# A mixture of experts behind causal attention: one fixed tile of 160 slots per expert in place of a list of 128-slot tiles, and results written by token and rank instead of added up in memory

**Trace summary.** One profiled execution on the slowest core, in us unless ns is written; L12 is line 12 of the kernel. 1 busy time (PEld: TensorE's weight loads), 2 busy tenths in 40 slices (PEclk: granted clock), 3 DMA queues, 4 the chain that ended last, 5 costly groups with the idle time before them and its releaser, 6 DMA issues.

```text
span 444.9 us, 9328 instructions
## 1 busy us (share of the span) xinstructions
PE 351.3 (79%) x2226; PEld 240.2 (54%) x2226; DVE 278.1 (63%) x1080; ACT 171.2 (38%) x415; POOL 238.7 (54%) x194
## 2 busy tenths in 40 slices
PE   2799839986899998989989888799778778778600
PEld 1346425553545454444558677677677677667400
DVE  7883828997798877681226556565566465555526
ACT  1134015541474656667522334333333333333300
POOL 2779600000177766756003777777777778677710
PEclk9999659998899999999999999999999999999955
DMA  6036871990034932322563999999999999999997
GB/s 206 0 147 176 251 189 39 223 374 3 4 133 138 277 135 105 136 103 106 155 191 98 265 304 283 288 301 294 284 303 278 275 297 268 288 280 266 288 257 252
DMA packets 71471, 91.90 MB, mean 207 GB/s; under 512 B 8632, under 2 KB 61464, under 8 KB 71448
## 3 DMA queue, kind: packets, MB, share of 16 engines
q1 hardware_dynamic: 45272, 60.54, 43.7%
q0 software_dynamic: 16032, 22.29, 24.0%
q10 hardware_dynamic: 10144, 8.79, 6.1%
HBM read 58.92 MB, written 32.41 MB: 205 GB/s over the span
## 4 chain that ended last, share of the span: by engine, by line
PE 28%; DMA 27%; DVE 16%; issue 12%; POOL 12%; ACT 2%; SPq 1%; DVEq 1%; POOLq 1%; ACTq 0%
DMA y_acc<-att_raw,dst 19%; POOL y_acc L653 7%; PE ps L879 7%; PE ps L895 7%; PE ps L841 6%; DVE ps L1155 4%; DMA qz<-neg_lo 3%; DVE mx_low L1158 3%; DMA probs<-y_acc 3%; DMA qk_parts<-probs 2%; PE ps L924 2%; ACT att_raw L748 2%; POOL qk_rot L613 1%; PE ps L882 1%; PE ps L784 1%
## 5 line engine op out<-in xcount | busy, mean ns | idle before, releaser
L653 POOL DMA_INDIRECT y_acc<-att_raw,dst x90 | 139.7, 1553 | 76.0 <-ACT att_raw L748 47.3
L709 ACT ACTIVATE probs<-ps 128x512 f32<-128x512 f32 (+3 forms) x192 | 87.9, 493 | 90.2 <-PE ps L882 71.8
L628 POOL DMA_INDIRECT slots<-rows,slot_i x64 | 61.7, 965 | 96.8 <-ACT probs L709 83.7
L952 PE MATMUL ps<-att,tile_bufs 128*96 128x128 f32 x720 | 94.2, 273 | 3.3 <-DVE att L1226 2.5
L952 PEld LDWEIGHTS ps<-att,tile_bufs 128*96 128x96 f32 x720 | 87.4, 163 | 13.7 <-issue 6.9
L841 PE MATMUL ps<-kz,qz 128*128 128x512 f32 (+3 forms) x192 | 80.4, 440 | 7.0 <-DVE mx_low L1158 4.6
L959 PE MATMUL ps<-tile_bufs,hidden_sb 96*128 96x256 f32 x180 | 58.9, 409 | 32.7 <-DVE hidden_sb L1234 28.8
L1155 DVE CUSTOM_DVE_ANT_0 ps<-ps,mask_qk 128x128 f32<-128x128 f32 (+3 forms) x128 | 61.6, 505 | 27.7 <-PE ps L841 26.0
L879 PE MATMUL ps<-qz,kz 128*128 128x512 f32 (+3 forms) x192 | 69.1, 375 | 10.3 <-DMA qz<-neg_lo 9.7
L748 ACT ACTIVATE att_raw<-ps,w_slot 128x256 f32<-128x256 f32 x90 | 42.7, 475 | 85.7 <-DVE dst L1220 57.1
L841 PEld LDWEIGHTS ps<-kz,qz 128*128 128x128 f32 x192 | 39.1, 208 | 38.3 <-DVE mx_low L1158 17.5
(11 more groups left out here) (135 smaller groups left out, 307.1 us busy)
## 6 DMA issues: line engine op xcount, KB each, us to landing
tile_bufs<-w_gu SPq DMA_DIRECT2D x96, 192.0 KB, 4.6
tile_bufs<-slots SPq DMA_DIRECT2D x96, 160.0 KB, 4.5
tile_bufs<-w_down ACTq DMA_DIRECT2D x88, 96.0 KB, 3.9
y_acc<-zero SPq DMA_DIRECT2D x12, 384.0 KB, 3.8
qk_parts<-probs SPq DMA_DIRECT2D x4, 1024.0 KB, 6.8
qz<-qk_parts SPq DMA_DIRECT2D x16, 256.0 KB, 5.6
probs<-y_acc SPq DMA_DIRECT2D x3, 1024.0 KB, 8.8
kz<-qk_parts SPq DMA_DIRECT2D x8, 256.0 KB, 4.0
```

What stands on the lines that cost most here:

```text
L628: pool.indirect_dma_start(slots[:, :], bass.IndirectOffsetOnAxis(ap=slot_i[:, t, k:k + 1], axis=0), rows[:, t, :], None).then_inc(s_scat, 16)
L653: pool.indirect_dma_start(y_acc[u][:, :], bass.IndirectOffsetOnAxis(ap=dst[u][:, 0:1], axis=0), y_sb[u], None, compute_op=ALU.add).then_in ...
L709: act.activation(probs[:, s % P_SLOTS, j, lo:hi], ps[:, B_BANKS[n % len(B_BANKS)], lo:hi], ACT.Exp, scale=DK ** -0.5).then_inc(s_be, 1)
L952: last = pe.matmul(ps[0:I, 2 + b, w * P:(w + 1) * P], wgu[u][:, (2 * c + w) * I:(2 * c + w + 1) * I], xgT[b][:, c * P:(c + 1) * P], start= ...
```

**Starting point.**

- median of three runs: 447.67 us (445.33 to 447.72)
- the profiled execution: 446.8 us, span 444.9 us
- PE busy: 351.3 us (79%)
- DVE busy: 278.1 us (63%)
- POOL busy: 238.7 us (54%)
- ACT busy: 171.2 us (38%)
- DMA moved: 91.90 MB, mean 207 GB/s
- mean granted TensorE clock: 0.945 of full speed

**Task.**

```python
def _moe_forward(hidden_states, gate_weight, w_gate, w_up, w_down):
    x = hidden_states.reshape(-1, h)
    logits = x @ gate_weight.T
    scores = jax.nn.softmax(logits, axis=-1)
    topk_w, topk_idx = jax.lax.top_k(scores, K)          # K = 8 of 64
    topk_w = topk_w / jnp.sum(topk_w, axis=-1, keepdims=True)
    flat_ids = topk_idx.reshape(-1)
    sorted_tokens = jnp.repeat(x, K, axis=0)[jnp.argsort(flat_ids)]
    g = jax.lax.ragged_dot(sorted_tokens, w_gate, group_sizes)
    u = jax.lax.ragged_dot(sorted_tokens, w_up, group_sizes)
    out = jax.lax.ragged_dot(jax.nn.silu(g) * u, w_down, group_sizes)
    y = jnp.sum(out[inv].reshape(-1, K, h) * topk_w[:, :, None], axis=1)

x = x + attention(xn) + moe(xn)
```

**Modification.** The list of tiles is replaced by one tile of fixed place for every expert, in order, so that expert numbers and weight addresses are known when the kernel is built. A tile holds up to 160 slots: 128 as before, and a spare part of 32. The spare parts of four experts (a quad) share one 128-partition tile: it is transposed once, its columns are put behind the 128 of each expert for gate and up, and for down four matmuls with 32 stationary columns each fill one bank. What an expert has over 160 goes through a loop at the end, four tiles of 128 a turn. Weights are loaded for four experts at a time, into a ring of four quads. Each slot's row carries, in place of token number and weights, eight destinations (token times 8 plus rank); the result is written there, without weight and without addition, to `y_all` of 8192 rows, and rows beyond an expert's count go to trash rows behind it. The zeroing of `y_acc` is dropped. At the end the 8 results of each token are loaded and VectorE adds them up with their weights, in 64 steps of 128x256. The front stage and attention stay, but for the tables made beside it.

```diff
-TOK, EXP, WGT = D, D + 1, D + 1 + K
+EXP, DEST = D, D + K
+LROW = D + 2 * K
 W_ROW = DC * 2 * I + D
 MASKED = -1.0e30
 TAKEN = -3.0e38
 EPS = 1e-5
 LN_BATCHES = (0, 2, 5, NT)
 PAIRS = N * K
-U = 8
-FIRST = 2
-STEPS = -(-(PAIRS // P + E - 1 - FIRST) // U)
-MIN_STEPS = -(-(E - FIRST) // U)
-TILES = STEPS * U + U
-NY = 4
-QUARTERS = 4
+EG = 4
+QUADS = E // EG
+XT = P // EG
+CAP = P + XT
+RING = 4
+NB = 2 * EG
+LEFT_QUADS = 16
+LEFTS = EG * LEFT_QUADS
+Q_ROW = EG * W_ROW + (EG + 1) * LROW
...
-        y_acc = [dram(f"y_acc{j}", [N + P, D]) for j in range(NY)]
+        slots = dram("slots", [PAIRS + CAP, ROW])
+        y_all = dram("y_all", [PAIRS + (NB + 2) * P, D])
...
-            def zero_scratch():
-
-                for j in range(NY):
-                    for r in range(0, N + P, 3 * P):
-                        sp.dma_start(y_acc[j][r:r + 3 * P, :].rearrange("(p a) d -> p (a d)", a=3),
-                                     zero[:, :]).then_inc(s_zeroed, 16)
-                sp.dma_start(slots[PAIRS:PAIRS + P, :], zero[:, 0:ROW]).then_inc(s_zeroed, 16)
+            def zero_spare_slots():
+                for r in range(0, CAP, XT):
+                    sp.dma_start(slots[PAIRS + r:PAIRS + r + XT, :], zero[0:XT, :]).then_inc(s_zeroed, 16)
...
+            def load_weights(q):
+                b = q % RING
+                sp.dma_start(w_all[b][:, :, 0:DC * 2 * I],
+                             w_gu[q * EG:(q + 1) * EG].rearrange("a p i -> p a i")).then_inc(s_wt[b], 16)
+                sp.dma_start(w_all[b][0:I, :, DC * 2 * I:W_ROW],
+                             w_down[q * EG:(q + 1) * EG].rearrange("a i d -> i a d")).then_inc(s_wd[b], 16)
+
+            def load_rows(q):
+                b = q % RING
+                _, first = nc.values_load_multi_w_load_instructions(
+                    main_row[0:1, q * EG:(q + 1) * EG], engines=[mybir.EngineType.SP],
+                    min_val=0, max_val=PAIRS, skip_runtime_bounds_check_because=BOUNDED)
+                for j in range(EG):
+                    sp.dma_start(xg[b][:, j, :], slots[bass.ds(first[j], P), 0:LROW]).then_inc(s_xg[b], 16)
+                    sp.dma_start(xg[b][j * XT:(j + 1) * XT, EG, :],
+                                 slots[P:PAIRS + CAP, :][bass.ds(first[j], XT), 0:LROW]).then_inc(s_xg[b], 16)
+
+            sp.wait_ge(s_table, 2)
+            sp.wait_ge(s_zeroed, 16 * (CAP // XT))
+            sp.wait_ge(s_bp, HG * (last_step(BLOCKS.index((1, 1))) + 1))
+            load_weights(0)
+            load_weights(1)
             sp.wait_ge(s_scat, 16 * NT * K)
-            more = sp.value_load(steps_i[0:1, 0:1], min_val=MIN_STEPS - 1, max_val=STEPS - 1)
-
-            def numbers(turn):
-
+            load_rows(0)
+            load_rows(1)
+            sp.wait_ge(s_bp, HG * (last_step(BLOCKS.index((2, 1))) + 1))
+            for q in range(2, RING):
+                load_weights(q)
+                load_rows(q)
+            for q in range(RING, QUADS):
+                sp.wait_ge(s_T, EG * (q - RING + 1))
+                sp.wait_ge(s_xT2, q - RING + 1)
+                sp.wait_ge(s_meta, q - RING + 1)
+                load_rows(q)
+                sp.wait_ge(s_dx, q - RING + 1)
+                load_weights(q)
+
...
+            for t in range(NT):
+                sp.dma_start(y_in[t], y_all[0:PAIRS, :].rearrange("(t p k) d -> t p k d", p=P, k=K)[t]).then_inc(s_yl[t], 16)
+            for t in range(NT):
+                sp.wait_ge(s_sum, sums.index((t, K - 1)) + 1)
+                sp.dma_start(out.rearrange("(t p) d -> t p d", p=P)[t], x_sb[:, t, :]).then_inc(s_out, 16)
+            sp.wait_ge(s_out, 16 * NT)
...
-            pool.wait_ge(s_zeroed, 16 * (3 * NY + 1))
-
-            def add(n, u, before):
+
+            def write(n, u, dest):
 
                 pool.wait_ge(s_y, n + 1)
-                wait_turn(pool, s_add[u], 16 * before)
-                pool.sem_inc(s_turn, 1)
-                pool.indirect_dma_start(y_acc[u][:, :], bass.IndirectOffsetOnAxis(ap=dst[u][:, 0:1], axis=0),
-                                        y_sb[u], None, compute_op=ALU.add).then_inc(s_add[u], 16)
-
-            more = pool.value_load(steps_i[0:1, 0:1], min_val=MIN_STEPS - 1, max_val=STEPS - 1)
-
-            def step(s):
-                for u in range(FIRST, U + FIRST):
-                    add(s * U + u, u % NY, s * (U // NY) + u // NY)
-
-            for n in range(FIRST):
-                add(n, n, 0)
-            step(0)
-            with pool.Fori(1, STEPS) as s:
-                with pool.If(s <= more):
-                    step(s)
+                pool.indirect_dma_start(y_all[:, :], bass.IndirectOffsetOnAxis(ap=dest, axis=0),
+                                        y_sb[:, u, :], None).then_inc(s_wr[u], 16)
+
+            def write_spare(q):
+                pool.wait_ge(s_yx, q + 1)
+                pool.indirect_dma_start(y_all[:, :], bass.IndirectOffsetOnAxis(ap=dst[:, q % RING, EG:EG + 1], axis=0),
+                                        y_x[:, q % 2, :], None).then_inc(s_wrx[q % 2], 16)
+
+            for n in range(E):
+                q, j = divmod(n, EG)
+                pool.wait_ge(s_meta, q + 1)
+                write(n, n % NB, dst[:, q % RING, j:j + 1])
+                if j == 1 and q:
+                    write_spare(q - 1)
+            write_spare(QUADS - 1)
...
+            def result(n, u, b, written):
                 act.wait_ge(s_dn, n + 1)
-                act.wait_ge(s_meta, n + 1)
-                wait_turn(act, s_add[u], 16 * added)
-                act.activation(y_sb[u], ps[:, 4 + b, 0:D], ACT.Copy, scale=w_slot[u][:, 0:1]).then_inc(s_y, 1)
-
-            def step(s):
-                later = experts(s + 1)
-                for u in range(FIRST, U + FIRST):
-                    n = s * U + u
-                    tanh(n, u % 2)
-                    result(n - 1, (u - 1) % NY, (u - 1) % 2, s * (U // NY) + (u - 1) // NY)
-                    load_down(later[u - FIRST], u - FIRST)
-
-            tanh(0, 0)
-            for n in range(1, FIRST):
-                tanh(n, n)
-                result(n - 1, n - 1, n - 1, 0)
-            step(0)
-            with act.Fori(1, STEPS) as s:
-                with act.If(s <= more):
-                    step(s)
-            result(more * U + U + FIRST - 1, FIRST - 1, FIRST - 1, more * (U // NY) + U // NY)
+                wait_turn(act, s_wr[u], 16 * written)
+                act.activation(y_sb[:, u, :], ps[:, 4 + b, 0:D], ACT.Copy).then_inc(s_y, 1)
+
+            def spare_result(q):
+                act.wait_ge(s_dx, q + 1)
+                wait_turn(act, s_wrx[q % 2], 16 * (q // 2))
+                act.activation(y_x[:, q % 2, :], ps[:, 7, 0:D], ACT.Copy).then_inc(s_yx, 1)
+
+            act.wait_ge(s_ad, len(a_order))
+            for n in range(E):
+                tanh(n, n % 2)
+                if n:
+                    result(n - 1, (n - 1) % NB, (n - 1) % 2, (n - 1) // NB)
+                if n % EG == 1 and n > EG:
+                    spare_result(n // EG - 1)
+            result(E - 1, (E - 1) % NB, (E - 1) % 2, (E - 1) // NB)
+            spare_result(QUADS - 1)
...
+            def transpose_spare(q):
+                pe.wait_ge(s_xg[q % RING], 128 * (q // RING + 1))
+                wait_turn(pe, s_xTe2, q)
+                for c in range(DC):
+                    last = pe.transpose(ps[:, 6, c * P:(c + 1) * P], xg[q % RING][:, EG, c * P:(c + 1) * P], ident[:, :])
+                last.then_inc(s_xT2, 1)
+
+            def gate_up(n, b, w_of, xT, width=CAP):
                 pe.wait_ge(s_Te, n + 1)
-                pe.wait_ge(s_wt[u], 16 * turn + 16)
                 wait_turn(pe, s_h, n - 1)
                 for w in range(2):
                     for c in range(DC):
-                        last = pe.matmul(ps[0:I, 2 + b, w * P:(w + 1) * P], wgu[u][:, (2 * c + w) * I:(2 * c + w + 1) * I],
-                                         xgT[b][:, c * P:(c + 1) * P], start=(c == 0), stop=(c == DC - 1))
+                        last = pe.matmul(ps[0:I, 2 + b, w * CAP:w * CAP + width],
+                                         w_of[:, (2 * c + w) * I:(2 * c + w + 1) * I],
+                                         xT[:, c, 0:width], start=(c == 0), stop=(c == DC - 1))
                 last.then_inc(s_gu, 1)
 
-            def down(n, u, b, turn):
+            def down(n, u, b, w_of):
                 pe.wait_ge(s_h, n + 1)
-                pe.wait_ge(s_wd[u], 16 * turn + 16)
-                pe.matmul(ps[:, 4 + b, 0:D], hh[b], wdn[u], start=True, stop=True).then_inc(s_dn, 1)
-
-            def step(s):
-                for u in range(FIRST, U + FIRST):
-                    n = s * U + u
-                    gate_up(n, u % U, u % 2, s + u // U)
-                    transpose_rows(n + 2, (u + 2) % U, u % 2, s + (u + 2) // U)
-                    down(n - 1, (u - 1) % U, (u - 1) % 2, s + (u - 1) // U)
-                    wait_turn(pe, s_y, n - 1)
-
```

(248 more changed lines are left out.)

219 lines of the change are left out of this document (132 added, 87 removed).

**Forecast.** The prediction took the changed expert stage as bound by PE and DMA together; 235 us before it + 147 stage + 9 loop + 35 end = 426 us of span, with 2 us outside it 428 us, range 413 to 443.

**Outcome.** Run time went down by 6.6%.

The changed kernel takes 416.39 us (median of 10 runs, 413.96 to 419.28) against 446.63 us for the kernel before on the same chips (441.73 to 448.76, 10 runs). The ratio is 0.934, with a 95% interval of 0.930 to 0.938. The profiled execution after has a span of 413.6 us, 31.3 us less than before.

The account below looks back on a forecast made before the run.

Parts of the forecast that it names:

- the core of the forecast: Expert stage: 90 tiles at 2.1 us each become 64 experts at about 2.1 us each.
- 80 writes of about 965 ns: Expert stage: GpSimd issues 80 plain writes at 965 ns, not 1553 ns, and stays below TensorE's time.
- bound by transfers: Expert stage before the change: DMA full at share 1.11, 290 GB/s, with additions into memory holding results back.
- the slow case of 461 us: Writes keep 1553 ns plus 0.49 us idle, 164 us; two loop turns add 25 us; chance of slower 0.08.
- the expert stage, 147 us forecast: Fixed experts after the change: 133 us of TensorE work, with gaps 147 us, bound by PE and DMA together.
- 2.1 us of TensorE an expert: Expert stage: 1.69 us a tile, grown by wider gate, up and transposes and spare down matmuls; 133 us in all.
- 14 us of gaps: Expert stage: gaps put on top of 133 us of TensorE work, giving 147 us.
- The overlap that the forecast read for the spare parts: Expert stage: down matmuls with 32 stationary columns overlap four at a time, 384 of 512 ns in 42.0 us.
- The turn of the loop: 9 us forecast: Last loop, after the fixed experts: one turn is likely, costing some 9 us.
- The end: 35 us forecast: After the loop: 8.4 MB loaded in 29 us hiding most sums; with last write, sums and store 35 us, not 24.
- Attention was forecast within 2 us: Stage before the experts: attention's time should stay within 2 us of before.
- the 426 us of the forecast's sum: Whole span: 235 + 147 + 9 + 35 = 426 us, with 2 us outside it 428 us.

**Why the prediction was right, and which of its steps missed.**

**The main cause: 64 fixed tiles in place of 90, at a pace that did not worsen.** The expert stage fell from 188.8 us for 90 tiles (2.10 us each) to 128.8 us for 64 experts (2.01 us each), and 60.0 us is all that is won; 28.7 us are given back elsewhere (14.2 us in a turn of a loop for what is over 160 rows, 13.4 us at the end, 1.1 us ahead of the stage), which leaves the 31.3 us of the span. Cutting the kernel before to 66 of its 90 tiles, nothing else changed, took 49.4 us off (447.7 to 398.3 us); its stage fell by 47.9 us, 2.00 us for each tile left out, so the 26 tiles stand for some 52 of the 60.0 us. This was the core of the forecast, and it held.

**The plain writes made the wider tile affordable.** The forecast had GpSimd issue 80 writes of about 965 ns in place of 1553 ns, and so stay out of the way. They take 959 ns. With the additions put back into the changed kernel, the last result of the fixed experts is issued 22.1 us later after the stage's start; the whole kernel then takes 454.55 us, 38.2 us more than with writes and 1.4% more than before the change. The part of the 38.2 us that is not in the expert stage is a later end of attention (17.4 us in the profiled executions), which came with zeroing the destination. In the kernel before, the plain write alone gave 23.0 us. So neither part is the gain alone: the 64 wider tiles with additions are paced by GpSimd, which issued 22 additions in 40 us, 1.82 us each, and 1.25 of them an expert are 2.3 us. The Trainium skill, DMA: Bandwidth & Descriptors, section "Rules for kernel authors", says that nothing holds the bytes between an accumulating DMA's read and its write, so that one has to wait for the earlier one's semaphore. The trace of the kernel before has this wait: VectorE waited 58.7 us in all, in 57 waits from 240 to 415 us, for the addition that held the buffer. In the changed kernel every row is written once, and no such wait is left.

**What bound the stage before was named loosely.** The prediction said that the stage was bound by transfers, the DMA engines full at a share of 1.11, with the additions holding results back. The order of the two is the other way. In the kernel before, with plain writes of the same bytes, the pace went from 2.10 to 1.88 us a tile and the DMA share fell to 0.95. With eight buffers in place of four the pace went to 1.96 us, and only then did TensorE wait for loads. The additions' turns came first, the loads close behind. The stage was also read a little short: TensorE's last down matmul ends at 424.0 us, not 421, so it took 188.8 us and not 187. (And the slow case of 461 us counts the 2 us outside the span: its four terms make 459.)

**The step that missed most: the expert stage, 147 us forecast, 128.8 us measured.** The forecast had 2.1 us of TensorE an expert (133 us) and put 14 us of gaps on top, bound by PE and DMA together. The stage took 2.01 us an expert and there were next to no gaps: TensorE was busy for 40.00 of 40 us in the middle and 127.20 of 128.8 us in all. So the 14 us of gaps were a term without a wait behind it, and the 2.1 us were a little high too: they grew from 1.69 us of busy time a tile, read where TensorE was often interrupted, while a tile of 128 columns takes 0.87 + 0.22 + 0.43 = 1.52 us back to back (read in the changed kernel with gate and up at 128 columns). The wider gate and up add 0.22 us to that and the shared spare part 0.24 us, 1.98 us in all. DMA did not bind: with gate and up at 128 columns in place of 160 and the same transfers, the stage fell to 115.1 us and the kernel to 402.3 us, at 334 GB/s in place of 323. A DMA share of 1.05 was no bound here: SyncE, which loads into a ring of sixteen experts, spent 25.0 us waiting for TensorE to free a part of it. The overlap that the forecast read for the spare parts is there: four down matmuls with 32 stationary columns take 0.57 us together, where one with 128 takes 0.43 us. The Trainium skill, TensorEngine Tiling (Array Packing), section "Tiling Modes", has tiles that take weights and multiply independently of one another, and the 0.57 us agree with it.

**The turn of the loop: 9 us forecast, 14.2 us measured.** The forecast took four tiles at the stage's pace. In the loop they run one behind another: ScalarE takes a tile's result out before it starts the next tile's tanh, so each down matmul waits for the one before it, and then for its own tanh and products. The four start 1.97 us apart (368.90, 370.87, 372.83, 374.80 us), after 3.8 us in which the rows are transposed, taken out and worked up to the first down matmul, and with 4.5 us behind for the last result, its issue and its landing (2.40 us): 3.8 + 3 x 1.97 + 4.5 = 14.2 us.

**The end: 35 us forecast, 34.3 us measured, but for another reason.** The forecast had 29 us of loads with most of the sums hidden under them. The first load landed 4.95 us after its start. The loads ran at up to 427 GB/s and their share falls at 400 us; the 64 sums run one behind the other from 384.25 us to 411.4 us, 0.42 us each, and are what the end waits for; 2.2 us go into the last store. That the size came out right was luck: the loads were forecast too slow and the sums as hidden, and the two errors cancelled.

Attention was forecast within 2 us and ended 1.1 us later. In all the span came out at 413.6 us, 12.4 us under the 426 us of the forecast's sum: 18.2 us from the stage and 0.7 from the end, less 5.2 us that the loop and 1.3 us that the start took more.

**What to carry to other kernels.**

Count how many tiles of a list are second tiles and padding: here 26 of 90, and a spare part of 32 rows for each expert, shared by four, left one turn of four tiles, at a quarter more columns for each. Results that are scattered with addition into shared rows cost twice, in the issuing engine's time and in the wait for the buffer's last addition; giving each result a row of its own and adding in the chip afterwards costs a fixed end (here 13.4 us more) in place of a price per tile. When a stage is rebuilt, price it by the engine that has the most work, and put gaps on it only where a wait is named that makes them.

**What the runs showed of the hardware.**

- An indirect transfer of 128 rows of 1 KB took GpSimd 959 ns as a write and 1553 ns as an addition in the mean, the same within a few ns in every run, with four or eight buffers; single additions took up to 1593 ns.
- Additions load the DMA engines more than writes of the same size. In the kernel before, the queue of the indirect transfers had 16032 packets and a share of 24.0% for 22.29 MB; with plain writes in place of the additions it had 7392 packets and 13.8% for the same bytes:

```profile
q0 software_dynamic: 16032, 22.29, 24.0%
q0 software_dynamic: 7392, 22.29, 13.8%
```

- Stores of zeros that nothing waits for still cost, when they stand ahead of loads that are waited for in the queue of the engine that issues both. With four more buffers zeroed in the kernel before (4.7 MB), SyncE issued stores from 141.98 us for 13.36 us, the loads of attention's queries followed at 161.61 us in place of 144.25 us, TensorE waited 6.4 us for them, and the expert stage started 13.1 us later. With the destination of the changed kernel zeroed (9.7 MB) it was 16.40 us of issue from 143.77 us, a wait of 13.1 us and a start 17.4 us later. The 4.7 MB that the kernel before zeroes anyway cost next to nothing, and dropping them won nothing at the stage's start (1.1 us later): SyncE issues them from 86.12 us for 10.75 us, and has nothing to issue from 98.8 us, when one more small store of zeros is out, until 112.30 us.

```profile
86.12 10.75 SPq L429 DMA_DIRECT2D y_acc<-zero  x12
112.30 0.51 SPq L464 DMA_DIRECT2D qz<-neg_hi  x1
144.25 1.12 SPq L452 DMA_DIRECT2D qz<-qk_parts  x2
```
